# A two-layer decoder on eight cores: one first transfer, fewer small steps in the hyperbolic sums, masks as steps of their own, and a new order of the queues

## The chip, the cores and the metric

The kernel runs on all 8 cores of one Trainium2 chip. Every core computes 2 of the 16 batches, with the same program and no exchange between cores. The time is the device time of one launch in microseconds (us), set by the slowest core. Lower is better.

## The reference, cut to what matters

The input x has 16 batches of 128 tokens by 128 features; a context of 96 features by 120 keys belongs to each batch. Six blocks follow each other, each added to x:

```python
x = x + L0_attn(layernorm(x))            # 16 heads of 8, causal, ALiBi slopes
x = x + L0_xattn(layernorm(x), ctx)      # 16 heads of 8, then a two-layer MLP
x = x + L0_ffn(layernorm(x))             # 16 experts, top 2, Lorentz (hyperbolic) sums
x = x + L1_attn(layernorm(x))            # 16 heads of 8, causal, values scaled by a gate
x = x + L1_xattn(layernorm(x), ctx)      # 16 heads of 64
x = x + L1_ffn(layernorm(x))             # 4 experts, top 1, own layer norm at the end
```

The third block is the one in which small steps change. Its expert outputs s are completed by a time coordinate `sqrt(sum(s*s) + 1)`, and are summed one after another by

```python
def _lresnet(x, y, w):
    z = x + w * y
    inner = -z[..., :1] ** 2 + jnp.sum(z[..., 1:] ** 2, -1, keepdims=True)
    return jnp.sqrt(C) * z / jnp.sqrt(jnp.clip(-inner, EPS))
```

once for each of the two chosen experts (weights w1, w2) and once for the shared expert. Each sum divides by a square root that depends on the one before.

## The kernel before, in words

A core holds its two batches in two slots, 0 and 1, each with four PSUM banks of its own (`b[s][0]` to `b[s][3]`). Tokens lie on the 128 partitions. The program has one instruction stream per engine: TensorE (PE), VectorE (DVE), ScalarE (ACT), GpSimd (POOL) and SyncE (SP) for transfers. Each stream is a merge of the two slots' step lists. The table `ORDER` writes the merge out by hand: a digit takes the next step of slot 0 or of slot 1. An engine runs its stream strictly in that order, so a step that waits holds up all that stands behind it, of the other slot too. Steps of different engines are tied by semaphore counts (`wait_ge`, `then_inc`); `link` makes DVE wait for its own last result.

The start: SP loads x of slot 0 and slot 1, then the constants `ident` and `head`, the bf16 constants (`ident`, `causal`, `slope_q`, `slope_k`), the cross-attention weights, the contexts and so on. ACT's queue issues the first weights `W[0]` and the packed bias rows `raw`, which POOL splits in three bf16 parts (`split_rows`) that SP writes back to `row_parts`; these are first read in step a1.out. Normalization (`stats_of` L574 to L582, POOL's rsqrt L314, `norm` L587) leads to the transposition `flip` (L873), the copy xT (L370, L373) and the projections (L885 to L892). DVE builds `k_by_head` (step kx, L603). PE then adds the causal mask to each bank by a matmul (L910), two banks in step bias and the other two (2 and 3) at the head of `scores`, after its three waits (q, kx, v), adds slopes in the first attention (L916) and multiplies (L931). DVE takes the maxima and subtracts (L622 to L625), PE transposes (L941), ACT takes exponentials (L403).

The expert block: PE computes hidden layers (L1027), spreads masks (L1043), the squares' sums (norms, L1051 to L1061), and the output products in two halves (outA, outB: 8 matmul passes each, L1074, then L1078), the transposition of the sums (nflip, L1066) and of the outputs (oflip, L1084). ACT copies outputs (L476) and scales the time parts (L482). DVE's `shared_output` (L725) and `outputs` (L731 to L739) form sums of squares and cross products; L734 adds one to the squares. POOL takes powers: L318 for three roots, L323 for each of the three rescalings. Between them stand `length_one` (L752 to L762), `length_two` (L766 to L770) and `length_three` (L774 to L777), which run in steps e.step0, e.step1, e.step2. `gate_keys` (L611 to L613) computes the gate of the second causal attention, for which `v_out` (L387) waits.

PE also has steps that multiply zeros (L879, `keep_warm`) so that it is not idle: of slot 0, three after e.step0's inner value is ready, one after step1's, one after step2's, one after the variance var4 (x4.warm); of slot 1 five, five, two and three. Each of these waits for its event. In PE's stream before the change the part around them reads (step:slot):

```
e.outB:0 e.norms:1 e.oflip:0 e.outA:1 e.warm0:0 e.warm1:0 e.nflip:1 e.outB:1 e.warm2:0
x4.warm:0 e.oflip:1 x4.flip:0 a2.proj:0 a2.bias:0 e.warm0:1 e.warm1:1 a2.scores:0
e.warm2:1 x4.warm:1 x4.flip:1
```

## Time and profile before

| | |
|---|---|
| time, median of 3 runs | 147.43 us (146.75 to 147.52) |
| profiled execution | 147.86 us, span of its slowest core (6) 146.1 us |
| spans of the 8 cores | 142.7 to 146.1 us |
| PE busy | 121.7 us (83% of the span) |
| DVE busy | 95.4 us (65%) |
| ACT busy | 71.2 us (49%) |
| POOL busy | 20.6 us (14%) |
| chain that ended last | PE 44%, ACT 21%, DVE 19%, issue 7%, DMA 4%, POOL 2% |

The span runs from the first to the last instruction of a core; the 1.76 us between it and the device time lie around it. The profile is of one execution, on the slowest core unless another is named. [...] A busy share is an average over the span; the chain shows what set the end.

### The profile page before, as it was taken

The page shows a single profiled execution, that of the slowest core. Times are in us where ns is not written, and L with a number is a line of the kernel's source. Part 1 is how long each engine was busy: PE and PEld are TensorE (multiplying, and loading weights), DVE is VectorE, ACT ScalarE, POOL GpSimd, SP SyncE. Part 2 cuts the span into 40 slices and gives each one's busy share as a digit, 9 for nine tenths or more (in the row PEclk, how much of TensorE's full clock was granted, in tenths as well). Part 3 has the DMA queues.
Part 4 walks back from the last instruction along what each step waited for, and adds up shares of the span by engine and source line. Part 5 has one row for each costly group of instructions (what it writes and reads, how often), then busy time and mean ns, then how long its engine had stood idle before and what let it go on. Part 6 is the DMA issues. An engine that isn't in the chain of part 4 may idle for free.

```text
span 146.1 us, 2813 instructions; the slowest of 8 cores (142.7 to 146.1 us)
## 1 busy us (share of the span) xinstructions
PE 121.7 (83%) x1063; PEld 89.6 (61%) x1068; DVE 95.4 (65%) x319; ACT 71.2 (49%) x218; POOL 20.6 (14%) x40
## 2 busy tenths in 40 slices
PE   6279789997989998999495988969979887997880
PEld 2043358874766797988272525446968685895860
DVE  2353996689924648938886889795379975432512
ACT  3021487427965698336003115458379998402010
POOL 2193000110001100002351330001010002020101
PEclk9968999999999999999959599999999999999998
DMA  4899999940000000000000000000000000000000
GB/s 110 177 272 220 424 304 298 302 123 7 0 0 0 4 0 0 4 0 0 0 2 0 0 4 0 0 0 0 4 0 2 0 7 0 0 4 0 7 11 18
DMA packets 3261, 8.43 MB, mean 58 GB/s; under 512 B 592, under 2 KB 2000, under 8 KB 2896
## 3 DMA queue, kind: packets, MB, share of 16 engines
q1 hardware_dynamic: 2960, 7.73, 18.3%
q10 hardware_dynamic: 288, 0.52, 1.6%
q8 instruction: 8, 0.13, 0.4%
q14 instruction: 5, 0.04, 0.1%
HBM read 7.73 MB, written 0.13 MB: 54 GB/s over the span
## 4 chain that ended last, share of the span: by engine, by line
PE 44%; ACT 21%; DVE 19%; issue 7%; DMA 4%; POOL 2%; POOLq 0%; SPq 0%; DVEq 0%; ACTq 0%
ACT big L431 6%; PE banks L1074 5%; DMA x_in<-x_dram 4%; PE banks L931 4%; DVE big L625 3%; PE banks L941 3%; DVE top L624 3%; PE banks L1134 3%; PE banks L1161 3%; PE banks L1093 3%; ACT big L403 2%; PE banks L1098 2%; PE banks L957 2%; PE banks L910 2%; PE banks L993 2%
## 5 line engine op out<-in xcount | busy, mean ns | idle before, releaser
L314 POOL TENSOR_TENSOR rstd<-variance,powers 128x1 f32<-128x1 f32 x14 | 7.8, 558 | 92.3 <-DVE variance L582 90.0
L403 ACT ACTIVATE big<-banks 128x512 f32<-128x512 f32 (+1 forms) x24 | 13.5, 603 | 4.4 <-PE banks L941 4.2
L941 PE MATMUL banks<-const,big 128*128 128x128 f32 (+1 forms) x96 | 13.7, 278 | 1.1 <-ACT big L396 0.7
L624 DVE TENSOR_REDUCE top<-banks 128x4 f32<-128x512 f32 (+1 forms) x18 | 12.1, 672 | 3.6 <-PE banks L931 3.6
L941 PEld LDWEIGHTS banks<-const,big 128*128 128x128 f32 (+1 forms) x96 | 10.4, 140 | 5.2 <-ACT big L396 2.2
L625 DVE TENSOR_TENSOR big<-banks,top 128x512 f32<-128x512 f32 (+1 forms) x18 | 12.2, 680 | 0.6
L431 ACT ACTIVATE big<-banks,top 128x120 f32<-128x120 f32 x32 | 11.4, 438 | 1.5 <-DVE top L786 1.5
L1074 PE MATMUL banks<-big,weights 128*128 128x256 f32 x32 | 9.3, 443 | 0.0
L879 PE MATMUL banks<-zeros 128*128 128x512 bf16 x24 | 7.3, 408 | 2.2 <-DVE small L753 1.3
L1161 PE MATMUL banks<-big,weights 128*128 128x128 f32 x64 | 8.3, 282 | 0.8 <-DVE big L817 0.8
L431 ACT ACTIVATION_READ_ACCUMULATOR big<-banks,top 128x1 f32 x32 | 8.9, 285 | 0.0
L1027 PEld LDWEIGHTS banks<-xT,weights 128*128 128x128 f32 x64 | 8.4, 191 | 0.3
L373 ACT ACTIVATE xT<-banks 128x128 f32<-128x128 f32 x10 | 2.8, 277 | 11.8 <-PE banks L873 11.8
L1027 PE MATMUL banks<-xT,weights 128*128 128x128 f32 x64 | 8.4, 275 | 0.0
L1161 PEld LDWEIGHTS banks<-big,weights 128*128 128x128 f32 x64 | 7.8, 192 | 1.0 <-DVE big L817 1.0
L873 PE MATMUL banks<-const,xn 128*128 128x128 f32 x12 | 3.7, 312 | 5.2 <-DVE xn L587 5.2
L957 PE MATMUL banks<-big,v_ones 128*32 128x128 f32 (+1 forms) x192 | 7.5, 278 | 0.3 <-ACT big L403 0.2
L1074 PEld LDWEIGHTS banks<-big,weights 128*128 128x128 f32 x32 | 6.9, 225 | 1.3 <-issue 0.2
L396 ACT ACTIVATE big<-banks,top 128x128 f32<-128x128 f32 (+1 forms) x24 | 6.8, 372 | 1.0 <-DVE top L622 1.0
L931 PE MATMUL banks<-k_by_head,q_heads 32*128 32x512 f32 (+1 forms) x48 | 6.5, 612 | 0.7 <-ACT q_heads L380 0.7
L910 PE MATMUL banks<-const 128*128 128x512 bf16 x16 | 5.9, 460 | 1.3 <-ACT v_ones L387 0.6
L879 PEld LDWEIGHTS banks<-zeros 128*128 128x128 bf16 x29 | 2.9, 108 | 6.3 <-issue 2.1
(219 smaller groups left out, 272.2 us busy)
## 6 DMA issues: line engine op xcount, KB each, us to landing
weights<-weights_dram SPq DMA_DIRECT2D x1, 1801.0 KB, 13.4
weights<-weights_dram SPq DMA_DIRECT2D x1, 1410.0 KB, 22.3
weights<-weights_dram SPq DMA_DIRECT2D x2, 512.0 KB, 17.0
weights<-weights_dram SPq DMA_DIRECT2D x1, 768.0 KB, 10.5
const<-c_dram SPq DMA_DIRECT2D x1, 512.0 KB, 15.5
weights<-weights_dram SPq DMA_DIRECT2D x1, 449.5 KB, 8.0
row_parts<-dense_part_ SPq DMA_DIRECT2D x3, 128.2 KB, 20.6
weights<-weights_dram SPq DMA_DIRECT2D x1, 259.0 KB, 15.7
```

Source lines behind the costliest of these rows:

```text
L403: act.activation(probs[s][0:keys, 4 * T * g:4 * T * g + 4 * T], b[s][g][0:keys, :], ACT.Exp, scale=scale)\
L431: ins = act.activation(probs[s][:, C * h:C * h + C], b[s][g][:, at:at + C], ACT.Exp, bias=top[s][:, h:h + 1], accum_out=rsum[s][:, h:h + 1])
L624: link(dve.tensor_reduce(largest, sc, AX.X, ALU.max))
L625: dve.tensor_tensor(shifted[s][:, 4 * keys * g:4 * keys * g + 4 * keys].rearrange("p (j t) -> p j t", j=4), sc, largest.unsqueeze(2).to_br ...
L879: pe.matmul(b[s][0], zeros[:, 0:128], zeros[:, :], start=True, stop=True)
L910: pe.matmul(b[s][g].rearrange("p (j t) -> p j t", j=4), k16("ident"), k16("causal").unsqueeze(1).to_broadcast([128, 4, T]), start=True, st ...
L931: pe.matmul(b[s][g][:, 0:4 * keys], qq[s][rows_, :], kx[s][rows_, 0:4 * keys], start=(a == 1), stop=True).then_inc(ev[f"scores{a}"][s], 1)
L941: last = pe.transpose(b[s][g][0:keys, T * j:T * j + T], shifted[s][:, at:at + keys], ident)
L957: last = pe.matmul(b[s][2 * half][VW * j:VW * j + VW, 0:T], vv[s][0:keys, VW * h - VW // 2 * r:VW * h - VW // 2 * r + VW], probs[s][0:keys ...
L1027: last = pe.matmul(b[s][k][:, 128 * c:128 * c + 128], w(2, name)[:, at:at + 128], xT[s][:, :], start=False, stop=(c == 3))
L1074: pe.matmul(to.rearrange("p (j t) -> p j t", j=2), w(2, "w2")[:, 128 * c:128 * c + 128], chunks[:, :, c, :], start=(c == 0), stop=False)
L1161: pe.matmul(to, w(5, "w1")[:, FI * e + 128 * c:FI * e + 128 * c + 128], fT[s][:, T * e:T * e + T], start=(e == 0), stop=False)
```

## The change

One tensor `first` of 128 rows by 388 columns (x of both slots, `ident`, `head`; 194 KB) is packed by the host and loaded by SP's first transfer, in place of three transfers. `W[0]` is SP's second transfer instead of ACT's first, the bf16 constants the third, the weights of the cross attention the fourth, both contexts in one transfer the fifth, and the bias rows the sixth instead of ACT's second. ACT issues no transfer.

In the expert block a column of ones in the bias rows makes the sums of squares contain the one that L734 added; cross products leave column 0 out. `weight_terms` computes four terms of w1 and w2 ahead of the roots (two were computed there before). `length_one` has seven small operations instead of nine, `length_two` three instead of four.

The masks of banks 3 and 2 become steps `mask3` (waits for kx) and `mask2` (waits for q and v) ahead of `scores`, in both causal attentions.

`ORDER` is new for all four engines. PE's stream begins `x0.flip:0 x0.flip:1 x0.warm:1 x0.warm:0 a0.proj:0 a0.proj:1 a0.bias:0 a0.mask3:0 a0.mask2:0 a0.scores:0 a0.bias:1 a0.mask3:1 a0.mask2:1 a0.scores:1 a0.flip0:0`; before it was `x0.flip:0 x0.warm:0 x0.flip:1 a0.proj:0 a0.bias:0 a0.scores:0 x0.warm:1 a0.proj:1 a0.bias:1 a0.flip0:0 a0.scores:1`. Around the hyperbolic sums it now reads:

```
e.outB:0 e.oflip:0 e.norms:1 e.outA:1 e.nflip:1 e.outB:1 e.warm0:0 e.warm1:0 e.warm2:0
x4.warm:0 e.oflip:1 x4.flip:0 a2.proj:0 e.warm0:1 a2.bias:0 a2.mask3:0 a2.mask2:0 a2.scores:0
e.warm1:1 e.warm2:1 x4.warm:1 x4.flip:1
```

DVE takes x0.stats and x0.norm of slot 1 ahead of those of slot 0, a0.kx:1 right behind a0.kx:0 (before: after a0.shift1:0), and e.step1:1 ahead of a2.kx:0 (before: behind it). The warm counts are not changed.

```diff
-CONST32 = [("ident", 128), ("head", 4), ("iota", NE), ("iota_up", NE), ("origin", D), ("pair", 96)]
+FIRST = [("x0", D), ("x1", D), ("ident", 128), ("head", 4)]
+CONST32 = [("iota", NE), ("iota_up", NE), ("origin", D), ("pair", 96)]
...
-    "pool": "01010100000101111101001101",
-    "act": "010011000000101111001100011011110000010011110110110001011001010110101000111000110100100001011111"
-           "10100010101011000101010110111011",
-    "dve": "010100010011110000101110100011110100011010001110001101101000010001011010111010011011101000111010"
-           "000000101011111110010001111100001111",
-    "pe": "001000111010000101100101100101010101110110001001011011010101010101101000101001110011001010011001"
-          "0001101110100110000101010111010101010110110100010010011100100101011011011111",
+    "pool": "10010100000101111101001101",
+    "act": "010011000000101110101100011011110000010011110110110001001101100101101000111100010011000001011111"
+           "10100100101011000101010110111011",
+    "dve": "101001000011110000011110100011110100011010001101010011101000010001011100111010011011101000111100"
+           "000000101011111110010001111100001111",
+    "pe": "011001000011110000001110010110001011010111011000001101101101010101010101010100100110101100011110"
+          "000100100001111010011110001010100111010110011011010100010100110100100101011011011111",
...
-            load(0, x_loaded, x_in, x)
-            load(1, x_loaded, x_in, x)
-            load_const(0, K32, c32, "ident", "head", fcol)
-            load_const(1, K16, c16, "ident", "slope_k", ccol)
+            sp.dma_start(first[:, :], x).then_inc(first_loaded, 16)
+            sp.dma_start(W[0][:, :], wts[0]).then_inc(w_loaded[0], 16)
+            load_const(0, K16, c16, "ident", "slope_k", ccol)
             sp.dma_start(W[1][:, :], wts[1]).then_inc(w_loaded[1], 16)
-            for n in range(SLOTS):
-                load(n, ctx_loaded, ctx_in, ctx)
+            sp.dma_start(ctx_both[:, :], ctx).then_inc(ctx_loaded, 16)
+            sp.dma_start(raw[:, :], rows).then_inc(rows_loaded, 16)
...
         @block.scalar
         def _(act):
-            act.dma_start(W[0][:, :], wts[0]).then_inc(w_loaded[0], 16)
-            act.dma_start(raw[:, :], rows).then_inc(rows_loaded, 16)
...
+                dve.memset(sm[s][:, 46:47], 2.0)
                 dve.memset(vv[s][:, :], 0.0).then_inc(vv_clear, 1)
...
                     link(ins)
-                    dve.tensor_scalar(sm[s][:, 34:35], sm[s][:, 27:28], sm[s][:, 27:28], 1.0, ALU.mult, ALU.add)
-                    link(dve.tensor_scalar(sm[s][:, 35:36], sm[s][:, 27:28], 2.0, None, ALU.mult))
+                    weight_terms()
...
                     square_of(0)
-                    link(square_of(1))
-                    dve.tensor_scalar(sm[s][:, 12:15], sm[s][:, 6:9], 1.0, None, ALU.add).then_inc(ev["otime_in"][s], 1)
-                    for at, i, j, to in ((36, 0, 1, junk), (37, 0, 2, z), (38, 1, 2, yy)):
-                        ins = dve.tensor_tensor_reduce(out=to[s][:, :], in0=oe[s][:, D * i:D * i + D],
+                    square_of(1).then_inc(ev["otime_in"][s], 1)
+                    for k, (i, j) in enumerate(((0, 1), (0, 2), (1, 2))):
+                        at = 36 + k
+                        ins = dve.tensor_tensor_reduce(out=crossed[s][:, D * k + 1:D * k + D], in0=oe[s][:, D * i + 1:D * i + D],
...
+                def weight_terms():
+                    dve.tensor_scalar(w1_twice, w1, 2.0, None, ALU.mult)
+                    dve.tensor_scalar(w2_twice, w2, 2.0, None, ALU.mult)
+                    dve.tensor_scalar(one_w1w1, w1, w1, 1.0, ALU.mult, ALU.add)
+                    link(dve.tensor_scalar(one_w2w2, w2, w2, 1.0, ALU.mult, ALU.add))
 
                 def length_one():
                     dve.wait_ge(ev["otime"][s], nth(n, "otime"))
-                    link(dve.tensor_scalar(sm[s][:, 45:46], t1, 2.0, w1, ALU.mult, ALU.add))
-                    dve.tensor_scalar(sm[s][:, 28:29], sm[s][:, 45:46], w1, 1.0, ALU.mult, ALU.add)\
+                    dve.tensor_scalar(sm[s][:, 34:35], t1, w1_twice, one_w1w1, ALU.mult, ALU.add)\
                         .then_inc(ev["inner"][s], 1)
-                    link(dve.tensor_scalar(p12, t1, t2, sm[s][:, 36:37], ALU.mult, ALU.subtract))
-                    link(dve.tensor_scalar(c2, p12, w1, t2, ALU.mult, ALU.add))
-                    dve.tensor_scalar(c2, c2, w2_twice, 0.0, ALU.mult, ALU.max)
-                    link(dve.scalar_tensor_tensor(sm[s][:, 40:42], sm[s][:, 9:11], t3, sm[s][:, 37:39],
+                    dve.tensor_scalar(p23, t2, t3, sm[s][:, 38:39], ALU.mult, ALU.subtract)
+                    link(dve.scalar_tensor_tensor(sm[s][:, 39:41], sm[s][:, 10:12], t1, sm[s][:, 36:38],
                                                   ALU.mult, ALU.subtract))
-                    dve.tensor_scalar(c3, p13, w1, t3, ALU.mult, ALU.add)
-                    dve.tensor_scalar(q23, p23, w2, None, ALU.mult)
+                    dve.scalar_tensor_tensor(q23, p23, 0.0, w2_twice, ALU.max, ALU.mult)
+                    link(dve.scalar_tensor_tensor(sm[s][:, 42:44], sm[s][:, 39:41], w1, sm[s][:, 10:12],
+                                                  ALU.mult, ALU.add))
+                    dve.scalar_tensor_tensor(sm[s][:, 42:44], sm[s][:, 42:44], 0.0, sm[s][:, 45:47], ALU.max, ALU.mult)
                     link(dve.tensor_copy(oe[s].rearrange("p (j d) -> p j d", j=3)[:, :, 0], sm[s][:, 9:12]))
...
-                    link(dve.scalar_tensor_tensor(c3, r1, c3, q23, ALU.mult, ALU.add))
-                    dve.tensor_scalar(c3, c3, 2.0, 0.0, ALU.mult, ALU.max)
+                    dve.scalar_tensor_tensor(half_sum, r1, c3, q23, ALU.mult, ALU.add)
...
+                def mask_third(a):
+                    pe.wait_ge(ev[f"q{a}"][s], nth(n, f"q{a}"))
+                    pe.wait_ge(ev[f"v{a}"][s], nth(n, f"v{a}"))
+                    mask_scores(2)
+
+                def mask_last(a):
+                    pe.wait_ge(ev[f"kx{a}"][s], nth(n, f"kx{a}"))
+                    mask_scores(3)
...
                     pe.wait_ge(ev[f"v{a}"][s], nth(n, f"v{a}"))
-                    if a != 1:
-                        mask_scores(2, 3)
                     if a == 0:
                         slope_scores()
...
+    a[0, c["s2"].start] = 1.0
     a[0, c["s2"].start + 1:c["s2"].stop] = i["L0_ffn_bs2"]
     for j, name in enumerate("AB"):
+        a[NE * j:NE * j + NE, c["e" + name].start] = 1.0
```

## Rows read from the trace of the kernel before

**Rows 1.** Spans and granted TensorE clock of two cores.

```profile
core 3: 143.1 us, clock 1.000
...
core 6: 146.1 us, clock 0.961
```

**Rows 2.** Chain that ended last, core 6: start us, us, what.

```profile
1.19 5.34 DMA x_in<-x_dram
...
10.38 0.85 PE banks L910 x2
```

**Rows 3.** DMA issues of core 6: KB each, us from issue to landing.

```profile
row_parts<-dense_part_ SPq DMA_DIRECT2D x3, 128.2 KB, 20.6
...
weights<-weights_dram ACTq DMA_DIRECT2D x1, 256.0 KB, 3.4
const<-c_dram SPq DMA_DIRECT2D x1, 224.0 KB, 6.1
```

**Rows 4.** Timeline of core 6, start: start us, us, engine, line, operation [idle before].

```profile
6.56 0.29 DVE L574 BATCH_NORM_STATS2 stats<-x_in 128x6 f32<-128x128 f32 x1 [1.98 <-DMA x_in<-x_dram]
...
8.89 0.64 PE L885 MATMUL banks<-xT,weights 128*128 128x128 f32 x2
...
9.75 0.63 PE L888 MATMUL banks<-weights,xT 128*128 128x128 f32 x2
...
13.36 0.69 DVE L624 TENSOR_REDUCE top<-banks 128x4 f32<-128x512 f32 x1 [2.16 <-PE banks L931]
```

**Rows 5.** The same view of core 4.

```profile
4.41 0.29 DVE L574 BATCH_NORM_STATS2 stats<-x_in 128x6 f32<-128x128 f32 x1 [2.29 <-DMA x_in<-x_dram]
...
7.32 0.69 PE L885 MATMUL banks<-xT,weights 128*128 128x128 f32 x2
```

**Rows 6.** Timeline of core 6, 66 to 80 us.

```profile
68.44 1.89 PE L1074 MATMUL banks<-big,weights 128*128 128x256 f32 x8
...
69.64 0.17 DVE L734 TENSOR_SCALAR small<-small 128x3 f32<-128x3 f32 x1
...
70.85 0.21 DVE L752 TENSOR_SCALAR small<-small 128x1 f32<-128x1 f32 x1 [0.40 <-POOL small L318]
71.10 0.21 DVE L753 TENSOR_SCALAR small<-small 128x1 f32<-128x1 f32 x1
...
72.73 0.22 DVE L766 SCALAR_TENSOR_TENSOR small<-small 128x1 f32<-128x1 f32 x1
...
73.38 3.53 PE L1074 MATMUL banks<-big,weights 128*128 128x256 f32 x8
...
74.22 0.20 DVE L774 TENSOR_SCALAR small<-small 128x1 f32<-128x1 f32 x1
...
76.37 0.15 DVE L580 TENSOR_SCALAR variance<-mean_var 128x1 f32<-128x1 f32 x1
...
78.99 0.33 PE L873 MATMUL banks<-const,xn 128*128 128x128 f32 x1 [1.06 <-DVE xn L587]
```

**Rows 7.** Stretches of core 6: busy PE, PEld, DVE, ACT, POOL; then granted clock.

```profile
74.00:76.00 2.00, 2.00 (x7) 1.56 (x6) 1.82 (x10) 0.00 (x0) 1.38 (x2) 0.50 0.01 4
...
80.00:82.00 2.00, 1.98 (x9) 1.66 (x10) 1.52 (x11) 0.28 (x2) 1.25 (x2) 0.53 0.00 0
```

**Rows 8.** Timeline of core 3, whose granted clock did not fall.

```profile
69.61 0.21 DVE L753 TENSOR_SCALAR small<-small 128x1 f32<-128x1 f32 x1
...
76.00 0.33 PE L873 MATMUL banks<-const,xn 128*128 128x128 f32 x1 [0.40 <-DVE xn L587]
```

**Rows 9.** Timeline of core 6, 81 to 98 us.

```profile
82.94 0.75 DVE L603 SCALAR_TENSOR_TENSOR k_by_head<-banks,weights,const 128x512 f32<-128x512 f32 x1
...
85.57 0.59 PE L910 MATMUL banks<-const 128*128 128x512 bf16 x2 [0.33 <-ACT v_ones L387]
...
86.09 1.14 PE L931 MATMUL banks<-k_by_head,q_heads 32*128 32x512 f32 x8
...
94.37 0.69 DVE L624 TENSOR_REDUCE top<-banks 128x4 f32<-128x512 f32 x1 [0.96 <-PE banks L931]
```

77 lines of the change are left out of this document (43 added, 34 removed).

## Prediction, made before the changed kernel was run

> **What bounds the kernel now.** I read the cores first. The slowest core's span is 146.1 us at a mean granted clock of 0.961, while core 3, with the clock always up, takes 143.1 us [rows 1]. So there are two things to look for: what makes a core late, and where the clock falls. The page's busy shares name no single bound (PE 83%, DVE 65%, ACT 49%), and the chain changes engine at nearly every step, so the work is two interleaved dependency chains, and the order in which an engine takes the two slots matters as much as the work. The chain starts with a transfer, 5.34 us for x [rows 2]. I then read the timeline of the start, on the slowest core and on core 4 [rows 4, 5], and that of the hyperbolic sums, where PE, otherwise full, has holes [rows 6, 7].
>
> **The start.** On core 6 DVE could begin the statistics of the second x at 6.56, and PE's first projection began at 8.89 [rows 4]. On core 4, which had both x by its second statistics, the first began at 4.41 and the projection at 7.32, 2.9 later [rows 5]. The changed kernel needs one landing for both slots and the identity. Now slot 1 goes first on DVE, and both transpositions and one warm matmul stand ahead of the first projection: I add 0.3, so the projection comes 3.2 after the landing (estimate). When does 194 KB land? At best as the first x of core 4 did (4.41), at worst as the second x did on core 6 (6.56). The 256 KB of `W[0]`, first in ACT's queue, took 3.4 from issue to landing [rows 3], which puts the smaller tensor near the lower end; with the spread of eight cores I take 4.7 for the slowest. That gives a projection at 7.9 instead of 8.89: minus 1.0 (bounds 7.6 and 9.8: minus 1.3 to plus 0.9).
>
> [...]
>
> The new order costs something there. From the projection to the first maximum took 4.47 (8.89 to 13.36) [rows 4]. Now slot 1's projection, 1.5 (8.89 to 9.75 plus 0.63) [rows 4], stands ahead of slot 0's masks and scores. The masks behind it run later, when matmuls have shorter durations: two masks took 0.85 at that place [rows 2] and 0.59 later [rows 9], so some 0.5 comes back over masks and slopes. In return `k_by_head` of slot 1 (0.75) [rows 9] is out of DVE's row of maxima and subtractions, on which the rest of this attention hangs. Net plus 0.3 (bounds minus 0.25, all masks quick, and plus 0.75, none). Start together: minus 0.7, bounds minus 1.6 and plus 1.6.
>
> `W[0]` behind the first transfer: it is needed at 7.9. The nearest row for it is the bf16 constants, deeper in the queue, with 6.1 from issue to landing [rows 3]; issued near 1.2 it would be there by 7.3. Cost nothing; should it take longer, every us beyond 7.9 counts in full. The same constants now move up a place. The bias rows move from ACT's second place to SP's sixth: POOL's split, behind which only x1.rsqrt stands, and SP's three writes come later. A write took 20.6 to land [rows 3] and is first read in a1.out, at the end of the second attention; no wait for it stands in the chain, and behind the first two blocks' work I cost the delay at nothing. With that cover gone PE would stall in a1.out, and every us of delay would count in full. The single context transfer and the two extra small memsets lie beside transfers and cost nothing. The weights' terms (two small operations more per slot, 0.2 each at most) lie behind PE's hidden layers, which fill PE at that time; without that cover, 0.3 each slot.
>
> **The hyperbolic sums: PE's order.** This is the largest term. After outA:1 (1.89) ended at 70.33, PE waited in warm0:0 for the inner value (71.10 plus 0.21) and in warm1:0 for the next (72.73), and only then did outB:1 run, from 73.38 to 76.91: 3.53 for the same eight passes [rows 6], because the granted clock had fallen to 0.50 behind the hole [rows 7]. In the new order nflip:1 and outB:1 follow outA:1 at once. oflip:0 now stands ahead of norms:1 and exposes ACT's copy, 0.65 of PE. So outB:1 runs from about 71.2 to 73.2, at full clock. It no longer sets the next step. What does is x4.warm:0, which waits for var4:0 and still stands ahead of oflip:1.
>
> So var4:0 must be followed. L734 goes (0.17 plus its gap: 0.2). L752 goes (70.85 to 71.10: 0.25). From L753 to L766 it took 1.63 for eight operations, of which four were linked; now six with three links, 1.32 by the same steps: 0.3. That is 0.75 at L766 [rows 6]. DVE's norms:1 then no longer waits for nflip:1 (another 0.2), so L774 comes at 73.25 instead of 74.22, and the variance (76.37) at 75.4, ready at 75.55. Rsqrt, normalization and transposition follow: x4.flip:0 at 76.65 instead of 78.99, minus 2.35 [rows 6]. On core 3 the transposition came 6.39 after L753, on core 6 7.89 [rows 6, 8]: 1.5 of the 2.35 is the fallen clock, the rest is the small steps.
>
> **From there to the scores.** Both slots gain the same 2.3 at their next step. Slot 1's sums save their 0.75 once more, and e.step1:1 ahead of a2.kx:0 takes the 0.75 of L603 [rows 9] out of slot 1's chain. kx:0 and the gate are then done by 81.6, v by 82.1, and only one mask (half of 0.59 [rows 9]) stands behind v: scores:0 at 82.6 instead of 86.09 [rows 9], minus 3.5. The five zeros of warm0:1 run ahead, during which the gate is computed. x4.flip:1 then finds ten zeros ahead of it (warm1:1 has moved behind the scores): it gains 3.1 rather than 3.5. In slot 1's attention mask3 is out of the way (0.3) and v comes 0.1 earlier; DVE sat idle 0.96 for those scores at 94.37 [rows 9], so 0.4 counts. Middle together: minus 3.5, bounds minus 2.0 (a core like core 3, on which no clock was lost) and minus 4.2.
>
> After 98 us nothing is removed; swapped steps there (x5.norm:1 ahead of l.peak0:0, and such) stand at 0, bounds plus and minus 0.4.
>
> **The sum.** Against the profiled execution: minus 0.7, minus 3.5, so 4.2 off core 6's span: 141.9. The slowest core need not be the same one: those that had no clock to win back gain only some 2 to 2.5. I add 0.5 for the maximum over eight cores: 142.4. With the 1.76 around the span, 144.2; the profiled execution was 0.43 above the median, so 143.7.
>
> **Rivals.** (1) The clock falls elsewhere. PE is now sparse from 74.4 to 77.7, waiting for var4:0 and for xT. In the kernel before the clock also fell after the hole at 78 to 80, and stood at 0.53 from 80 to 82 [rows 7], under slot 0's projections. If it falls under the projections and the masks and stays down into the scores, the 1.5 is given back: 145.2. For it speaks that the hole is as long as the old one; against it, that the zeros of warm0:1 then take the low clock and not the scores. [...] (2) The start does better: first landing near 4.4 on all cores, no clock lost before 12 us, quick masks: 142.3. Core 4 of today shows that such a start happens. (3) Only the small steps pay: oflip:1 or shared_output:1 is held by something behind outB:1 (ACT's copy and time part come 0.6 later by the exposed oflip:0), and the start is even: minus 0.97 and little more, 146.4. Against it: 2.4 us of slack between outB:1's end at 73.2 and var4:0. (4) Slower: everything on one queue. If `W[0]` behind the first transfer lands as late as 12.5, the first projection starts 4.6 later than I say and eats the middle's gain: 148.2. It decides from a landing at about 12.1; `W[0]` alone took 3.4 and even the fourth transfer of the queue 6.1, so this would take twice the worst row.
>
> **How the numbers follow.** My forecast, 143.7 (by itself 142.8 to 144.7), has 0.55; rival 1 0.20; rival 2 0.11; rival 3 0.10; rival 4 0.04. The likeliest gives the time. The range, 142.2 to 146.0, reaches from rival 2 to beyond rival 1 and leaves out rival 4 and most of rival 3. A difference of 0.5% (0.7 us) is about what a measurement of this kernel tells from none: faster means below 146.7, which holds for all of the first three cases and for most of rival 3: 0.92; same 0.04; slower 0.04.
>
> **What would show it.** Statistics of both slots back to back, one idle time ahead of them; the first projection of the slowest core at 7.4 to 8.4. L1074's second half of slot 1 at about 1.9 and not 3.5, starting before the first zeros of L879. L873 of slot 0 some 2.3 earlier, scores of slot 0 (L931) some 3.5 earlier relative to the start, DVE's idle time before slot 1's first maximum at 0.6 or less. I am wrong if PE's hole now lies ahead of oflip:1 and the clock is low through the scores, if the first landing is past 6, or if the gain at 86 us is lost again by 98.

## The result and the profile after

The changed kernel takes 143.18 us (median of four runs, 142.31 to 143.28) against 147.19 (four runs, 146.75 to 147.52) for the kernel before beside it. The ratio is 0.9705, with a 95% interval of 0.9673 to 0.9737: 4.0 us faster by the medians, and 3.0% by the ratio. The prediction was 143.7 (142.2 to 146.0). The profiled execution took 143.15 us; its slowest core has a span of 141.3, so 1.85 lies around the span. Executions in which one die ran over 1% longer at a lower clock, or that took over 1.5% more than the fastest of their kernel, are left out of all ratios and averages over executions, not of the medians. "Granted clock" is the share of full speed that the trace records for TensorE in a stretch; every record of these runs has 1.00 or 0.50, and the text calls them the full and the lower level. Spans and mean granted clocks of four of the changed kernel's cores, which answer to [rows 1]:

```profile
core 1: 141.3 us, clock 0.988
core 2: 141.3 us, clock 0.988
core 4: 138.6 us, clock 0.987
core 5: 138.4 us, clock 0.987
```

The cores still lie 2.9 us apart. To see where time went, I took the same eight landmarks from the timeline of each core: the first statistics on DVE, PE's first projection, DVE's first maximum, the first row of e.outputs:0 (L731 in both kernels), slot 0's next variance, x4.flip:0, slot 0's scores, x4.flip:1, and the span's end. The table has the us from one landmark to the next, as means over the eight cores of one execution:

```
                    stats  proj.  max    outp.  var.  flip:0 scores flip:1  end   span
before               3.97   3.93   4.59  55.29  7.67   2.08   7.10   2.88  57.07  144.6
after                3.77   3.32   5.00  53.97  6.48   1.21   5.86   3.24  57.22  140.1
difference          -0.20  -0.61  +0.41  -1.32 -1.19  -0.87  -1.24  +0.36  +0.15   -4.5
```

All columns but four are the same to 0.15 us on the eight cores of a kernel. The four that differ are the first statistics (before 3.29 to 4.41; after 3.17 to 4.21), the projection before (2.91 to 5.17; after 3.23 to 3.38), the first maximum (before 4.27 to 5.34; after 3.66 to 6.13), and flip:0 before (1.22 on three cores, 2.52 to 2.64 on five; after 1.21 on all). The profiled execution of the kernel before is one of its slower ones: over all executions the mean span fell by 4.1 and not by 4.5.

**The start.** PE's timeline of the changed kernel on core 4 and then on core 1, which answers to [rows 4, 5] (start, duration, engine, line, operation, idle before):

```profile
1.32 3.17 PE L857 MATMUL banks<-zeros 128*128 128x512 bf16 x7 [1.32 <-POOL zeros L301]
6.17 0.41 PE L878 MATMUL banks<-first,xn 128*128 128x128 f32 x2 [1.69 <-DVE xn L588]
6.93 0.46 PE L890 MATMUL banks<-xT,weights 128*128 128x128 f32 x2
8.34 1.03 PE L915 MATMUL banks<-const 128*128 128x512 bf16 x4
```

```profile
1.32 3.17 PE L857 MATMUL banks<-zeros 128*128 128x512 bf16 x7 [1.32 <-POOL zeros L301]
6.12 0.66 PE L878 MATMUL banks<-first,xn 128*128 128x128 f32 x2 [1.64 <-DVE xn L588]
7.03 0.77 PE L890 MATMUL banks<-xT,weights 128*128 128x128 f32 x2
9.72 1.91 PE L915 MATMUL banks<-const 128*128 128x512 bf16 x4
11.97 1.16 PE L943 MATMUL banks<-k_by_head,q_heads 32*128 32x512 f32 x8
```

Both cores do the same and reach the projection within 0.1 us of each other. The seven zeros have the durations of the lower level on both: they begin 0.43 us apart (only the first two 0.40). The zeros of e.warm0:1 on core 1 begin 0.43 apart too where the record is 0.50 (77.09 to 80.50), and the ten behind core 4's scores, at a record of 1.00, begin 0.22 apart (2.33 in all, from 79.19). Between the end of the seven at 4.49 and the first transposition PE is idle on both, 1.64 on core 1 and 1.69 on core 4. On core 4 the matmuls from the transposition to the scores have their short durations (0.41 for the two, 0.66 on core 1); its trace records the full clock from 5.15 to 73.42. On core 1 each matmul takes up to twice as long until 12 us, four masks 1.91 instead of 1.03, and the scores come at 11.97 instead of 9.53, 2.4 us later; the first record of the granted clock is there at 12.24. So on core 1 no fall in the hole made the matmuls long: those ahead of it (0.43 apart) and those up to 12 us, 6 us behind it, are the long ones alike. On core 0 the clock rose at 4.02, fell at 7.44 and rose again at 10.85. The mean granted clocks above do not show this (0.988 and 0.987): a stretch ahead of a core's first record is counted as full, and core 1 reads 1.00 from 6 to 12 us. Here the durations decide. The late scores are all the difference between the two spans of cores 1 and 4 (141.3 and 138.6, less 0.3 elsewhere). The time of the kernel is that of the slowest of eight cores, and each of the four executions has a late core in it (slowest spans 140.5 to 141.5, beside quickest ones of 138.2 to 138.7).

**The middle.** Core 2 of the changed kernel, which answers to [rows 6, 8, 9]; first DVE, then PE:

```profile
69.34 0.27 DVE L758 TENSOR_SCALAR small<-small 128x1 f32<-128x1 f32 x1 [0.41 <-POOL small L319]
70.56 0.22 DVE L771 SCALAR_TENSOR_TENSOR small<-small 128x1 f32<-128x1 f32 x1
71.67 0.21 DVE L778 TENSOR_SCALAR small<-small 128x1 f32<-128x1 f32 x1
73.81 0.15 DVE L581 TENSOR_SCALAR variance<-mean_var 128x1 f32<-128x1 f32 x1
89.26 0.69 DVE L625 TENSOR_REDUCE top<-banks 128x4 f32<-128x512 f32 x1 [0.74 <-PE banks L943]
```

```profile
74.02 0.39 PE L884 MATMUL banks<-zeros 128*128 128x512 bf16 x1 [1.28 <-DVE variance L581]
76.06 0.46 PE L890 MATMUL banks<-xT,weights 128*128 128x128 f32 x2 [0.70 <-ACT xT L370]
77.22 2.32 PE L884 MATMUL banks<-zeros 128*128 128x512 bf16 x5 [0.20 <-DVE small L758]
79.33 1.63 PE L915 MATMUL banks<-const 128*128 128x512 bf16 x4
80.90 1.14 PE L943 MATMUL banks<-k_by_head,q_heads 32*128 32x512 f32 x8
```

And its stretches, which answer to [rows 7] (busy us of PE, PEld, DVE, ACT, POOL, then the granted clock):

```profile
74.00:76.00 2.00, 0.94 (x4) 0.44 (x4) 1.91 (x12) 0.53 (x2) 0.61 (x2) 1.00 0.00 0
76.00:78.00 2.00, 1.74 (x9) 1.05 (x10) 1.52 (x13) 0.43 (x2) 1.33 (x2) 0.78 0.00 0
78.00:80.00 2.00, 2.00 (x6) 0.76 (x5) 1.86 (x10) 0.00 (x0) 0.72 (x1) 0.50 0.00 0
80.00:82.00 2.00, 2.00 (x12) 0.44 (x11) 1.80 (x8) 0.37 (x1) 0.55 (x1) 0.86 0.04 8
```

From L758 (before: L753) to the step of the second power it now takes 1.22 us, and 1.11 from there to the third. PE's hole ahead of the variance is 1.28 and the clock stays at full through it (1.00 from 72 to 76); it falls only once, at 77 to 81, under the zeros of e.warm0:1 and the masks. The scores at 80.90 run at the full clock again. One thing to see in the DVE column: 1.5 to 1.9 of every 2.00 us. DVE waits once, 0.41 us for the roots of slot 1 at 76.89, and from there it has no idle time until 85.99.

### The profile page after: what moved, and what is told of

It is laid out like the page before. It is cut to its first block, busy times and chain, and to the rows that moved or that the text cites. A ratio compares the mean times of both kernels' runs of the same rounds, so it can differ in the third digit from the quotient of the medians.

```text
span 141.3 us, 2813 instructions; the slowest of 8 cores (138.4 to 141.3 us)
## 1 busy us (share of the span) xinstructions
PE 121.5 (86%) x1064; PEld 89.3 (63%) x1068; DVE 93.2 (66%) x317; ACT 71.6 (51%) x218; POOL 21.0 (15%) x40
## 4 chain that ended last, share of the span: by engine, by line
PE 52%; DVE 18%; ACT 13%; issue 7%; POOL 5%; DMA 2%; POOLq 0%; DVEq 0%
ACT big L431 6%; PE banks L1039 5%; PE banks L884 4%; PE banks L953 4%; PE banks L943 4%; DVE big L626 3%; DVE top L625 3%; PE banks L915 3%; PE banks L1173 3%; PE banks L1146 3%; PE banks L1086 2%; PE banks L1110 2%; POOL rstd L315 2%; DMA first<-x_dram 2%; PE banks L969 2%
## 5 line engine op out<-in xcount | busy, mean ns | idle before, releaser
L953 PE MATMUL banks<-first,big 128*128 128x128 f32 (+1 forms) x96 | 14.0, 280 | 2.1 <-ACT big L396 1.6
L953 PEld LDWEIGHTS banks<-first,big 128*128 128x128 f32 (+1 forms) x96 | 10.4, 140 | 6.6 <-ACT big L396 3.3
L431 ACT ACTIVATION_READ_ACCUMULATOR big<-banks,top 128x1 f32 x32 | 9.5, 316 | 0.0
L884 PE MATMUL banks<-zeros 128*128 128x512 bf16 x25 | 7.9, 440 | 1.6 <-DVE variance L581 1.3
L1173 PEld LDWEIGHTS banks<-big,weights 128*128 128x128 f32 x64 | 7.8, 192 | 1.0 <-DVE big L822 1.0
L1086 PE MATMUL banks<-big,weights 128*128 128x256 f32 x32 | 7.7, 384 | 0.0
L319 POOL TENSOR_TENSOR small<-small,powers 128x3 f32<-128x3 f32 x4 | 3.4, 857 | 20.6 <-DVE small L715 16.9
L703 DVE TENSOR_TENSOR big<-banks,big 128x1024 f32<-128x1024 f32 x4 | 4.8, 1222 | 2.5 <-PE banks L1055 2.5
L969 PEld LDWEIGHTS banks<-big,v_ones 128*32 128x32 f32 (+1 forms) x192 | 4.5, 109 | 3.0 <-ACT big L403 2.3
## 6 DMA issues: line engine op xcount, KB each, us to landing
row_parts<-dense_part_ SPq DMA_DIRECT2D x3, 128.2 KB, 18.3
```

The costliest lines, as they stand in the source:

```text
L431: ins = act.activation(probs[s][:, C * h:C * h + C], b[s][g][:, at:at + C], ACT.Exp, bias=top[s][:, h:h + 1], accum_out=rsum[s][:, h:h + 1])
L884: pe.matmul(b[s][0], zeros[:, 0:128], zeros[:, :], start=True, stop=True)
L953: last = pe.transpose(b[s][g][0:keys, T * j:T * j + T], shifted[s][:, at:at + keys], ident)
L969: last = pe.matmul(b[s][2 * half][VW * j:VW * j + VW, 0:T], vv[s][0:keys, VW * h - VW // 2 * r:VW * h - VW // 2 * r + VW], probs[s][0:keys ...
L1086: pe.matmul(to.rearrange("p (j t) -> p j t", j=2), w(2, "w2")[:, 128 * c:128 * c + 128], chunks[:, :, c, :], start=(c == 0), stop=False)
L1173: pe.matmul(to, w(5, "w1")[:, FI * e + 128 * c:FI * e + 128 * c + 128], fT[s][:, T * e:T * e + T], start=(e == 0), stop=False)
```

## The experiments

Twelve kernels ran, in three groups. "Ratio" is to the kernel before on the same chip, with its 95% interval; "slowest" and "mean" are the span of the slowest core and the mean over the eight cores, each averaged over the executions of the kernel. The kernel before has 145.40 and 144.21 by that count (16 executions beside e1 to e4; 145.55 and 144.36 over the 26 beside e5 to e12), the changed kernel 141.18 and 140.10 (four).

```
                                 us      ratio   interval          slowest  mean
e1  before, sums' order        147.37   1.0011  0.9983 to 1.0039   145.56  144.22
e2  before, small steps        145.47   0.9870  0.9809 to 0.9932   143.55  142.16
e3  before, first transfer     146.00   0.9923  0.9896 to 0.9950   144.18  143.00
e4  after, pair put back       143.54   0.9756  0.9697 to 0.9815   141.65  140.41
e5  after, first orders back   142.44   0.9673  0.9638 to 0.9708   140.67  139.53
e6  after, experts' order back 143.34   0.9726  0.9695 to 0.9757   141.42  140.37
e7  after, scaled keys back    143.07   0.9697  0.9663 to 0.9730   141.12  139.87
e8  after, 13 first zeros      141.16   0.9585  0.9559 to 0.9611   139.42  138.96
e9  before, 13 first zeros     146.20   0.9914  0.9881 to 0.9946   144.35  143.07
e10 e9 and the sums' order     145.39   0.9889  0.9854 to 0.9924   143.72  142.85
e11 e8, 5 zeros in e.warm2:0   141.03   0.9569  0.9538 to 0.9600   139.18  138.81
e12 e11, 1 zero in e.warm0:1   143.49   0.9733  0.9700 to 0.9765   141.68  140.30
```

The landmarks of those that say most, as means over eight cores again (the start left of "outp.", the middle right of it; means over cores that differ are named in the text):

```
                    stats  proj.  max    outp.  var.  flip:0 scores flip:1  end
e1                   3.87   3.82   4.51  55.30  7.52   1.22   7.40   2.88  57.10
e2                   4.06   3.75   4.84  55.30  6.87   1.21   6.25   2.88  57.09
e3                   3.55   2.80   4.64  55.30  7.73   2.05   7.10   2.88  57.12
e4                   3.62   3.32   4.79  53.98  6.86   1.22   5.84   3.24  57.27
e5                   3.69   2.78   4.46  54.57  6.48   1.22   5.85   3.24  57.22
e6                   3.84   3.30   4.53  54.25  6.48   1.21   5.93   3.28  57.24
e8                   3.80   3.33   3.66  53.96  6.48   1.22   5.84   3.25  57.24
```

**One part alone, on the kernel before (e1, e2, e3), and one part taken out of the change (e4).** e1 moves two steps in TensorE's order and nothing else:

```
-  e.outA:1 e.warm0:0 e.warm1:0 e.nflip:1 e.outB:1 e.warm2:0
+  e.outA:1 e.nflip:1 e.outB:1 e.warm0:0 e.warm1:0 e.warm2:0
```

> The kernel before, with one move in TensorE's order: nflip:1 and outB:1 run right behind outA:1, ahead of warm0:0 and warm1:0. Theory A (the hole behind outA:1 and the low clock that follows it are the largest term): on the slow cores outB:1 takes 1.9 us instead of 3.5 and the transposition x4.flip:0 comes some 1.5 us earlier, limited by var4:0; 145.6 us. Theory B (the small operations carry the gain, since var4:0 holds oflip:1 in any order): 147.0 us, no difference.

Measured: no change, in the median, in the slowest core and in the mean over the cores (144.22 against 144.21). Its trace does show what I had wanted: outB:1 at 1.89 on every core and flip:0 at 1.22. On core 0, the slowest, this is what came for it (stretches as above, then two lines of PE's timeline):

```profile
74.00:76.00 2.00, 0.39 (x1) 0.10 (x1) 1.85 (x11) 0.00 (x0) 1.28 (x3) 1.00 0.01 4
78.00:80.00 2.00, 1.30 (x6) 1.06 (x6) 1.52 (x13) 0.46 (x1) 0.86 (x1) 0.50 0.00 0
82.00:84.00 2.00, 2.00 (x6) 0.67 (x5) 1.86 (x10) 0.14 (x1) 0.58 (x2) 0.50 0.00 0
```

```profile
70.69 1.89 PE L1073 MATMUL banks<-big,weights 128*128 128x256 f32 x8
81.36 3.96 PE L878 MATMUL banks<-zeros 128*128 128x512 bf16 x10
```

PE had only 0.39 us of work in 74 to 76, and the clock was at half from 78 to beyond 84. Ten zeros, which stand ahead of the scores in this order, took 3.96. So the hole was not filled but moved: work pulled ahead of it leaves PE idle behind it. What the clock takes there is less (scores 7.10 to 7.87 over the cores, instead of flip:0 1.22 to 2.64) but most cores pay it. One trace must not be asked for more than this: from e.outputs:0 to flip:1 e1's columns add up to 0.7 us less than those of the kernel before (19.0 and 19.7), but its profiled execution is the quickest of its ten (mean span 143.6 of 144.2) and that of the kernel before a slow one (144.6 of 144.2). Over all executions the two means agree to 0.01, with a spread that leaves room for some 0.3 either way and not for 1.5.

e2 makes the small steps of the hyperbolic sums alone: no copy of the three squares (L734), the inner value in one operation by terms worked out beside the weights, two columns at a time. Its core:

```
-  link(dve.tensor_scalar(sm[s][:, 45:46], t1, 2.0, w1, ALU.mult, ALU.add))
-  dve.tensor_scalar(sm[s][:, 28:29], sm[s][:, 45:46], w1, 1.0, ALU.mult, ALU.add)
+  dve.tensor_scalar(sm[s][:, 34:35], t1, w1_twice, one_w1w1, ALU.mult, ALU.add)
```

> The kernel before with the shorter hyperbolic arithmetic alone (ones in the bias rows, four terms of the weights ahead, seven and three small operations instead of nine and four), old order, old transfers, masks inside scores. Theory A: 0.75 us for each of the two slots, as the sums of slot 0 and those of slot 1 lie behind each other: 145.8 us. Theory B: the small operations carry most of the gain of the whole change: below 145 us. Theory C (outB:1, not the small operations, sets the end of this part): 147 us.

Measured: minus 1.75 by the medians, minus 1.9 by the ratio (1.0 to 2.8 by its interval), between Theory A and Theory B. "var." falls from 7.63 to 6.87, 0.76, and flip:0 is 1.21 or 1.22 on all eight cores, in the old order. The scores come at 6.06 on five cores and at 6.47 to 6.61 on three, where the clock falls late as in e1 (at 76.6 to 78.2); before, it was 7.10. The second half of slot 1's outputs on core 4 of e2, with the two waits ahead of it:

```profile
71.42 0.82 PE L886 MATMUL banks<-zeros 128*128 128x512 bf16 x3 [0.65 <-DVE small L760]
72.59 0.39 PE L886 MATMUL banks<-zeros 128*128 128x512 bf16 x1 [0.35 <-DVE small L773]
72.92 1.89 PE L1081 MATMUL banks<-big,weights 128*128 128x256 f32 x8
```

In [rows 6] the matmuls took 3.53 there, behind these idle times of core 6 of the kernel before:

```profile
71.60 0.59 PE L879 MATMUL banks<-zeros 128*128 128x512 bf16 x2 [1.27 <-DVE small L753]
73.00 0.39 PE L879 MATMUL banks<-zeros 128*128 128x512 bf16 x1 [0.81 <-DVE small L766]
```

Here 1.27 and 0.81 are 0.65 and 0.35. That the shorter waits are what keeps the clock up is my reading and no run tests it apart from the other edits of e2. The traces have this: with the long waits the clock fell ahead of flip:0 on five cores of eight (before), five (e3) and two (e9), and stayed up on the others; with the short ones and the pair in its old place it fell there on none of sixteen (e2, e4). What is shown is the edit that does it.

e3 has the first transfer alone (x of both slots, identity and head selector as `first`; `W[0]`, the raw rows and the bias rows in their new queues):

```
-  act.dma_start(W[0][:, :], wts[0]).then_inc(w_loaded[0], 16)
-  act.dma_start(raw[:, :], rows).then_inc(rows_loaded, 16)
+  sp.dma_start(first[:, :], x).then_inc(first_loaded, 16)
+  sp.dma_start(W[0][:, :], wts[0]).then_inc(w_loaded[0], 16)
...
+  sp.dma_start(ctx_both[:, :], ctx).then_inc(ctx_loaded, 16)
+  sp.dma_start(raw[:, :], rows).then_inc(rows_loaded, 16)
```

> The kernel before with the transfers of the changed one alone: one first transfer of 194 KB, W[0], constants and rows behind it on SyncE's queue, nothing on ScalarE's; old order everywhere. Theory A: the latest first projection of the eight cores moves from 8.9 to at most 7.8 us and the whole difference reaches the end, as the work behind it is a chain: 146.1 us. Theory B (the rest absorbs it, or the single queue makes W[0] late): 147.2 us or more.

Measured: minus 1.2 by the medians. The projection comes 2.69 to 2.84 after the first statistics on every core, where it was 2.91 to 5.17: the wait for a late second x is gone. The first maximum stays as uneven as it was (3.63 to 5.64), and the clock still falls ahead of flip:0 on five cores of eight (2.45 to 2.60, the others 1.22).

e4 is the changed kernel with the pair nflip:1, outB:1 put back behind e.warm1:0.

```
-  e.outA:1 e.nflip:1 e.outB:1 e.warm0:0 e.warm1:0
+  e.outA:1 e.warm0:0 e.warm1:0 e.nflip:1 e.outB:1
```

> The changed kernel with nflip:1 and outB:1 put back behind warm0:0 and warm1:0. Theory A: the hole behind outA:1 returns, with the low clock under outB:1 on most cores, and 1.5 to 2 us are lost: 145.0 us. Theory B (oflip:1 is held by x4.warm:0 in either order): 143.4 us.

Measured: plus 0.36. On each of the eight cores "var." is 6.86 instead of 6.48 and nothing else moves behind the first maximum. The line that holds the 0.38, on core 4 of e4: DVE's norms:1 waits for nflip:1, as it did in the kernel before.

```profile
69.97 0.17 DVE L708 CUSTOM_DVE_ANT_0 junk<-banks,masks 128x16 f32<-128x16 f32 x1 [0.31 <-PE banks L1077]
```

So in the change the order is worth 0.4 by DVE's wait, and nothing by the clock, because the small steps had removed the fall already.

**Other orders put back (e5, e6, e7).** e5 puts every engine's order up to the first attention back:

```
-  pe   x0.flip:0 x0.flip:1 x0.warm:1 x0.warm:0 a0.proj:0 a0.proj:1 a0.bias:0
-  dve  x0.stats:1 x0.stats:0 x0.norm:1 x0.norm:0 a0.kx:0 a0.kx:1 a0.shift0:0
...
+  pe   x0.flip:0 x0.warm:0 x0.flip:1 a0.proj:0 a0.bias:0 a0.mask3:0 a0.mask2:0 a0.scores:0 x0.warm:1 a0.proj:1
+  dve  x0.stats:0 x0.stats:1 x0.norm:0 x0.norm:1 a0.kx:0 a0.shift0:0 a0.shift1:0 a0.kx:1
...
```

> The changed kernel, with the orders of before put back on every engine up to the first attention and the steps around it (slot 0 first on VectorE and GpSimd, slot 0's masks and scores ahead of slot 1's projection, slot 1's scaled keys behind the second maximum); the single first transfer and all later orders stay. Theory A, from the two traces: the scaled keys of slot 1 stood inside VectorE's row of maxima and subtractions in the kernel before (15.29, 0.59 us of the row), and the row now ends 0.6 us earlier counted from the first maximum. Putting the orders back costs 0.6 less what the earlier first maximum gives back: 143.4 to 143.9 us. Theory B, my prediction's: the new order costs 0.3 net, so the old one is better: 142.9 us.

Measured: 142.44, 0.7 better than the changed kernel by the medians (the two intervals overlap by 0.0035 of the ratio; the mean over the cores has 0.6, and e7, which ran beside it and takes the changed kernel's time, is 0.6 slower). So Theory A missed, although its 0.60 is there (outp. 54.57 instead of 53.97). What outweighs it: the projection comes 0.54 earlier, and the first maximum takes 4.46 instead of 5.00. On the cores with a full clock from the start the two orders cost the same to 0.02 us (projection, maximum and outputs: 2.69, 3.60, 54.57 in e5; 3.23, 3.66, 53.98 in the changed kernel). Where the clock is low for a part of the start the new order, with more of PE's work ahead of the first maximum, loses more: the three add up to 62.1 as the mean of the other six cores of e5, and to 62.7 on cores 0, 1, 2, 3, 6 and 7 of the changed kernel.

e6 puts back TensorE's order of the experts' hidden layers, and ScalarE's beside it.

```
-  e.gate:0 l.v1:1 e.h1a:0 x2.flip:1 e.h1b:0 e.gate:1 e.h3a:0 e.h1a:1 e.h3b:0 e.flip:0
+  e.gate:0 l.v1:1 x2.flip:1 e.h1a:0 e.gate:1 e.h1b:0 e.h3a:0 e.h3b:0 e.h1a:1 e.flip:0
```

> The changed kernel with TensorE's order of before from x2.flip:0 to e.outB:0 (the hidden layers of the two slots), and ScalarE's beside it. My prediction gave these swaps no term. Theory A: they hold the second part of what the trace shows between the first maximum and e.outputs:0 (1.32 us less on every core, of which 0.58 lies in the first attention, so 0.74 here, where TensorE's idle 0.53 at 58.14 is gone): 143.8 to 144.0 us. Theory B: the end is set by something else later and the 0.74 is absorbed: 143.2 us.

Measured: 143.34, plus 0.16, less than such runs tell apart; the traces do, with "outp." at 54.24 to 54.27 instead of 53.97 on every core. So 0.28 of the 0.74 lies there. (On one core the clock was low into the scores, which came at 6.53; that is the 5.93 of the mean.)

e7 exchanges e.step1:1 and a2.kx:0 on DVE.

```
-  e.step1:1 a2.kx:0
+  a2.kx:0 e.step1:1
```

> The changed kernel with a2.kx:0 ahead of e.step1:1 on VectorE, as before. Theory A (my prediction): 0.6 to 0.75 us of slot 1's chain of sums: x4.flip:1 comes 0.6 later, and because slot 0's scores come up to 0.3 earlier about 0.3 is left at the end: 143.4 to 143.6 us. Theory B: both slots are bound by TensorE's zeros and masks there, and it moves nothing: 143.2 us.

Measured: 143.07, nothing. The lines of DVE on core 2 of e7 that bear on it:

```profile
78.16 0.75 DVE L603 SCALAR_TENSOR_TENSOR k_by_head<-banks,weights,first 128x512 f32<-128x512 f32 x1
79.92 0.21 DVE L777 TENSOR_SCALAR small<-small 128x1 f32<-128x1 f32 x1
83.45 0.34 DVE L587 TENSOR_SCALAR xn<-res,mean_var,rstd 128x128 f32<-128x128 f32 x1
```

In the changed kernel the same three begin at 78.76, 79.87 and 83.41. DVE has no idle time there; whichever of the two goes first, all that follows begins when both are done.

**The clock of the start, and of the middle (e8 to e12).** e8 changes one number of the changed kernel:

```
-  KEEP_WARM = {"start": (7, 8), ...
+  KEEP_WARM = {"start": (13, 8), ...
```

> The changed kernel with 13 instead of 7 matmuls on zeros ahead of the first transposition. The seven end at 4.49 on every core and the first transposition begins at 5.6 to 6.8; on cores 4 and 5 all matmuls behind it run at full clock and the first maximum comes 3.7 to 4.1 us after the first projection, on the other cores at half, and it comes 4.7 to 6.1 after. Theory A: the hole ahead of the transposition is what lets the clock fall, and filled it keeps every core like core 4: every span 138.2 to 139.5, time 141.0 to 141.6 us. Theory B: the clock does not follow that hole (it falls on most cores whatever stands there), and the zeros are hidden or cost 0.3: 143.2 to 143.5 us.

Measured: 141.16, 2.0 less than the changed kernel. The first maximum comes 3.65 or 3.66 us after the projection on all eight cores, and the executions lie within 0.23 us of each other. PE on core 2 and the spans of e8's cores 0, 2 and 6:

```profile
1.32 4.76 PE L857 MATMUL banks<-zeros 128*128 128x512 bf16 x13 [1.32 <-POOL zeros L301]
8.20 1.03 PE L915 MATMUL banks<-const 128*128 128x512 bf16 x4
```

```profile
core 0: 139.3 us, clock 1.000
core 2: 138.4 us, clock 0.987
core 6: 138.2 us, clock 0.987
```

The zeros reach up to the transposition at 6.03. The first record of the full clock stands at 3.99 to 7.26 on the eight cores, under or right behind the zeros (on core 2 at 4.97, where the zeros' distance goes from 0.43 to 0.22), and no fall is recorded on any core before 72 us. On core 0 the clock rose last, at 7.26, the thirteen took 5.73 us and the projection came 0.5 late. On core 7 they ended early and left 1.32 us idle, and the clock stayed up:

```profile
6.93 0.41 PE L878 MATMUL banks<-first,xn 128*128 128x128 f32 x2 [1.32 <-DVE xn L588]
```

So Theory A holds in its numbers and only in part in its reason. On six of the cores the first record of the full clock, at 4.43 to 7.26, stands under or right behind the eighth to thirteenth zero, which the changed kernel lacks. There it stands at 9.63 to 12.29 on five cores, at 5.15 and 5.22 on cores 4 and 5, and on core 0 at 4.02 with a fall at 7.44. So where the longer zeros ran most cores had an earlier rise, and not only a full clock that was kept up; and an idle time behind them need not be filled to the end (1.32 on core 7). Why cores 1 and 4 of the changed kernel part is not shown: behind the same seven zeros and nearly the same idle time, 1.64 and 1.69 us, core 4 had the full clock from 5.15 and core 1 from 12.24.

e9 is the same edit on the kernel before, e10 that and e1's order.

> The kernel before, with 13 instead of 7 matmuls on zeros ahead of the first transposition and nothing else. In it the first maximum comes 4.3 to 5.3 us after the first projection on all cores. Theory A: the clock of the start is an independent cost that both kernels pay, and this gets back 0.7 to 1.7 us of it: 145.5 to 146.5 us. Theory B: slot 0's second x lands up to 6.56 and a second hole (before the projection) lets the clock fall again, so zeros at the front pay little: 147.0 to 147.4 us.

> The kernel before with the order of the sums alone (slot 1's second half of the outputs ahead of slot 0's zeros) and the 13 zeros at the front. Beside the run of before with the 13 zeros it measures the order with less of the start's spread in it. Theory A (my prediction's largest term, 1.5 us on the cores whose clock falls): 0.7 us or more faster than that run. Theory B (what the order alone showed): the clock falls a few us later instead, under slot 0's zeros, masks and scores, and the two runs agree within 0.3 us.

Measured: e9 gains 1.0 over the kernel before. There too the first maximum comes 3.59 to 3.63 after the projection, but the projection stays at 2.81 to 5.23 behind the statistics, so a core with a late second x still sets the end. e10 is 0.8 below e9 by the medians (1.0 without its two slowest executions), 0.6 by the slowest core, 0.4 by the ratios and 0.2 by the mean over the cores, and the two intervals overlap over most of their length. In the traces two of e9's cores lose 1.2 and 1.5 us ahead of flip:0, and three of e10's lose 0.5 to 0.7 ahead of the scores. This lies between the two theories: the order exchanges a loss of 1.5 on some cores for one of 0.5 to 0.8 on as many or more. What it is worth alone, 0 as e1 has it or up to 1.0, these runs do not settle; they rule out the 1.5 that I gave it.

e11 fills part of the hole ahead of the variance, e12 takes zeros away ahead of slot 0's masks:

```
-  "start": (7, 8), "step0": (3, 5), "step2": (1, 2)
+  "start": (13, 8), "step0": (3, 5), "step2": (5, 2)        e11
+  "start": (13, 8), "step0": (3, 1), "step2": (5, 2)        e12
```

> The changed kernel with 13 zeros at the front and 5 instead of 1 in e.warm2:0, which fill part of TensorE's idle 1.27 ahead of slot 0's variance. Theory A: the low clock under slot 0's last projections, zeros and masks goes, and its scores come 0.5 to 1.5 us earlier: 140.0 to 140.8 us. Theory B: that stretch is set by VectorE's and ScalarE's steps and not by TensorE's clock, since from x4.flip:0 to the scores it takes 5.84 us on cores with and without the low clock: 141.2 us.

> As the run before it in this list (13 and 5 zeros), and with 1 instead of 5 zeros in e.warm0:1, which stand ahead of slot 0's masks. Theory A: TensorE's order holds slot 0's scores, and 0.9 (four zeros) or more comes off: 140.2 us. Theory B: the scores wait for the scaled keys and values, and fewer zeros move nothing or let the clock fall into slot 1's part: 141.2 to 141.8 us.

Measured: e11 is 141.03, no different from e8: from flip:0 to the scores it takes 5.84 on every core, with a fall of the clock in it (at 73.5 to 74.4 on cores 1, 2, 5 and 7) and without one (the other four), so PE's clock does not set that stretch. e12, with four zeros fewer than e11, is 143.49: 2.5 worse, which neither theory had. Core 7 of e12:

```profile
76.00:78.00 2.00, 1.02 (x2) 0.10 (x1) 1.86 (x9) 0.29 (x1) 0.90 (x2) 0.50 0.00 0
82.00:84.00 2.00, 2.00 (x6) 0.76 (x5) 1.97 (x5) 0.00 (x0) 0.00 (x0) 0.50 0.00 0
```

```profile
75.35 1.06 PE L915 MATMUL banks<-const 128*128 128x512 bf16 x2
78.74 2.09 PE L943 MATMUL banks<-k_by_head,q_heads 32*128 32x512 f32 x8
80.76 4.07 PE L884 MATMUL banks<-zeros 128*128 128x512 bf16 x10
```

PE waits for the scaled keys and values anyway (1.02 busy in 76 to 78), the scores run at half the clock, 2.09 instead of 1.14, and the ten zeros behind them 4.07 instead of 2.33. flip:1 comes 3.24 after the scores on the one core that kept its clock, and 4.42 to 6.08 on the others. This is my first rival, brought about by the experiment: it costs 2.5 us of time, more than the 1.5 I gave it.

## Why the prediction came out where it did

**The start: minus 0.7 predicted; e3 and e5 make it about minus 1.2 and plus 0.7.** The landing was near the forecast: the slowest core's statistics began at 4.21 (I took 4.7), and the projection at 7.59 at the latest (7.9). On core 2 `first` landed 3.2 us after its issue, `W[0]` 3.2 too, the 224 KB of constants 3.8, the raw bias rows 7.2 and a write of their parts 18.3: PE waits late for none of them. Over the eight cores `first` took 2.4 to 3.4 us from issue to landing. The order's cost had the right sign, but plus 0.3 was too little and rested on a wrong reason: I expected the masks to be quicker in their new place. On the cores that set the time they were not (four in 1.91), since the low clock of the start reached over all of them (the first records of cores 1 and 2 stand at 12.24 and 12.29). That low clock was there to be read in the kernel before: the two masks at 0.85 in [rows 2] against 0.59 in [rows 9] are the two levels, and not the place: core 6's record is 0.50 from 8.42 to 11.84 and 1.00 at 85 to 86. I took core 3 for one "with the clock always up" by its mean of 1.000 [rows 1], and core 4 for a start without a lost clock. In their traces the first record of the clock stands at 10.02 and 9.24, and all that runs before it has the long durations (the seven zeros 0.43 apart; the pair of L885 on core 4 0.69 from 7.32 and 0.49 from 11.49). So the start of my second rival, with no clock lost, was on no core of the kernel before; it came about with the 13 zeros (e8). The move of the scaled keys out of the row of maxima, for which I had set 0.75, goes with 0.60 (e5, which put several orders back at once).

**The middle: minus 3.5 predicted for core 6, and it is minus 3.9.** Counted from L731, slot 0's scores came at 17.45 on core 6 before and come at 13.57 on core 2 after. The terms:
- Small steps, 0.75: measured 0.76 (e2), and 1.0 more in slot 1's part ahead of the scores (7.10 to 6.06 on the cores of e2 that kept their clock). The 0.2 from there to the changed kernel's 5.84 lies in the masks' own steps and the order around them, which no run tested apart.
- norms:1 no longer behind nflip:1, 0.2: measured 0.38 (e4).
- The fallen clock, 1.5, which I put down to TensorE's order and called the largest term: this is the step that failed. The order alone gives nothing that ten executions show (e1), inside the change 0.4 and that by another wait (e4). The same 1.5 came with the small steps, which I had priced only by their own durations (e2, flip:0 at 1.21 on all cores). I had not asked what the shorter waits do to the clock behind them. The total held because both edits were in the change, and without the order it would have been short by 0.4 only.
- Scaled keys behind e.step1:1, 0.75 of slot 1's chain: nothing (e7), because DVE has no idle time there.
- Slot 1's masks and values, 0.4: the time from flip:1 to DVE's next maximum is 2.97 instead of 3.02, and DVE's idle time ahead of slot 1's scores is 0.74 where I wanted 0.6 or less and it had been 0.96 [rows 9]. Mostly a miss.
- Ten zeros ahead of x4.flip:1, 0.4 of slot 1's gain: measured 0.36 (2.88 to 3.24, on every core). Counted up to there core 6 gains 3.56, the middle's minus 3.5.

**A term that I did not have.** Between the first maximum and e.outputs:0 the change saves 1.32 us on every core. 0.60 comes with the first orders (e5), where the scaled keys left the row of maxima, and 0.28 with the order of the hidden layers (e6), which the diff swaps and which I passed over. Together that is 0.88; the other 0.44 is not traced to an edit. e6 did not put VectorE's order of that stretch back, nor the later weights' terms, and no run tells these apart.

**After 98 us: 0 predicted,** and the end column gives plus 0.15.

**The maximum over eight cores: plus 0.5 predicted, 1.1 measured.** Core 6 itself fell by 5.9, from 146.1 to 140.2, and the slowest core is now another, at 141.3. I reasoned that it would be one that had no clock to win back in the middle. Cores 1 and 2, the slowest now, did have one (flip:0 2.52 and 2.64 before); what makes them slowest is the clock of the start, with the first maximum 6.13 and 5.98 behind the projection.

So the forecast of 143.7 came close with a wrong cause and several wrong sizes in it, and in part by luck. The cause is that of the fallen clock: right in amount and given to the wrong edit. Two sizes, 0.75 and 0.4 for moves on a full engine, were near nothing. On core 6 the gain was 5.9 where I had 4.2: 1.3 is what I had not seen between the first maximum and the sums, 0.4 lies in the start. That 1.7 did not reach the result because 0.6 more went to the maximum, 0.1 lay around the span, and the 0.43 that I took off for a slow profiled execution was not there to take off, as the changed kernel's profiled execution is not a slow one (143.15 profiled, 143.18 the median): 143.7 less 1.7, plus 0.6, 0.1 and 0.5, is 143.2. Of the rivals, "the clock falls elsewhere" did happen as far as the place (0.50 in 78 to 80) but not the price: the zeros of e.warm0:1 take the low clock and the scores have the full one, as argued against it. "Only the small steps pay" is right about the order of the sums and wrong as a whole. "Everything on one queue" did not come near.

A version better than both kernels: the changed kernel with 13 first zeros, 141.16, or with 5 in e.warm2:0 too, 141.03; 6.1 us under the kernel before. Not tried: e5's order with the 13 zeros. By the sums above the two orders are equal once every core has its clock.

## What to carry to other kernels

Read the granted clock together with the spans of all cores: where they differ by some us and do the same work, find from when on the first matmuls have their short durations (the mean granted clock was the same on cores 2.7 us apart), and try more zeros at the front, one number, before any order is changed (six more gave 2.0 us here, e8). When two edits of a change could remove the same loss, give the loss to neither until each has run alone; a shorter chain beside a hole of TensorE was worth more than its own time here, by the clock behind the hole (e2: 0.76 up to the variance, and 0.87 more from there to flip:0 by the mean). A move within an engine that has no idle time around it was worth nothing here (e7), and filler that looked like waste (four zeros, 0.9 us at the full clock) was what kept 2.5 (e12).
